# The second norm's row moved to PSUM and the router's product into the shifts' bank, in the first attention stage of a two-layer kernel

**Profile.** How to read it: one execution, slowest core, us unless ns; L and a number is a source line. 1 busy time by engine, 2 the same in 40 slices (tenths; PEclk the granted TensorE clock), 3 DMA queues, 4 the chain that set the end, 5 groups by cost and what they waited for, 6 DMA issues and landing times. The chain is left out here.

```text
span 998.5 us, 25544 instructions
## 1 busy us (share of the span) xinstructions
PE 924.7 (93%) x8820; PEld 717.9 (72%) x8820; DVE 665.4 (67%) x1556; ACT 510.2 (51%) x1013; POOL 563.7 (56%) x718
## 2 busy tenths in 40 slices
PE   4888888889999999999999999869999999999998
PEld 3655566577888666666566666459989988989997
DVE  5999999868777444344444455478999856565653
ACT  3888888733555222222322322245445457666674
POOL 6778888514777399999999930375566201001000
PEclk9999999999999999999999999979999999999999
DMA  6678888679998459766765656344444120211110
GB/s 181 147 177 173 191 202 182 140 232 365 318 343 309 153 164 227 190 199 172 176 123 116 140 110 128 86 124 137 147 138 142 59 94 24 63 45 42 44 53 32
DMA packets 219379, 152.02 MB, mean 152 GB/s; under 512 B 139040, under 2 KB 203904, under 8 KB 217472
## 3 DMA queue, kind: packets, MB, share of 16 engines
q1 hardware_dynamic: 209984, 115.80, 45.9%
q0 software_dynamic: 9280, 34.67, 10.3%
HBM read 70.72 MB, written 48.10 MB: 119 GB/s over the span
## 5 line engine op out<-in xcount | busy, mean ns | idle before, releaser
L177 PE MATMUL Ye<-wm,hT 128*128 x852 | 105.1, 273 | 0.2 <-DVE hT L1271 0.2
L177 PEld LDWEIGHTS Ye<-wm,hT 128*128 128x128 f16 x852 | 83.1, 98 | 24.8 <-issue 1.4
L177 PE MATMUL S<-wm,rows 128*128 x420 | 99.1, 379 | 0.2 <-issue 0.2
L2046 ACT ACTIVATE gf<-H,bup,wdesc 128x256 f32<-128x256 f32 x128 | 71.7, 564 | 53.7 <-DVE g L2019 33.4
L177 PE MATMUL ST<-wm,rows 128*128 x408 | 96.1, 379 | 0.6 <-issue 0.6
L2075 PE MATMUL H<-T6s,wm 128*128 128x256 f16 x768 | 94.0, 273 | 2.6 <-PEq L1483 1.6
L2087 PE MATMUL Y<-wm,g 128*128 128x256 f16 x768 | 93.8, 273 | 1.1 <-DVE g L2019 1.1
L2019 DVE SCALAR_TENSOR_TENSOR g<-gf,g 128x512 f16<-128x512 f32 x64 | 44.3, 693 | 72.0 <-ACT g L2051 72.0
L442 DVE TENSOR_REDUCE nmx<-S 128x8 bf16<-128x1024 f32 x64 | 78.0, 1219 | 12.1 <-PE S L611 11.9
L2075 PEld LDWEIGHTS H<-T6s,wm 128*128 128x128 f16 x768 | 75.0, 98 | 11.9 <-issue 1.9
L2087 PEld LDWEIGHTS Y<-wm,g 128*128 128x128 f16 x768 | 75.0, 98 | 10.2 <-DVE g L2019 1.7
(11 more groups left out here) (301 smaller groups left out, 2358.6 us busy)
## 6 DMA issues: line engine op xcount, KB each, us to landing
stage<-in_L_ffn_W_dram SPq DMA_DIRECT2D x24, 512.0 KB, 7.5
xs_d<-zeros SPq DMA_DIRECT2D x36, 256.0 KB, 3.5
ys_d<-ye SPq DMA_DIRECT2D x71, 128.0 KB, 2.0
bw<-in_L_ffn_up_weights_dram POOLq DMA_DIRECT2D x7, 1024.0 KB, 5.6
bw<-_L_ffn_down_weights_dram POOLq DMA_DIRECT2D x7, 1024.0 KB, 5.6
xb<-in_x_dram SPq DMA_DIRECT2D x16, 256.0 KB, 3.7
cb<-in_ctx_dram SPq DMA_DIRECT2D x16, 256.0 KB, 3.4
x_d<-x SPq DMA_DIRECT2D x32, 128.0 KB, 3.4
```

Of the source, the lines that this page charges most:

```text
L177: last = nc.tensor.matmul(bank, left[:, xp, c, :], wm[:, kind, bass.ds(e, 1), wp, c * width:(c + 1) * width], start=i == 0 and c == 0, sto ...
L2046: nc.scalar.activation(gf[:, q, j, :], H6[b % 4][:, :], ACT.Gelu, bias=bup[:, b:b + 1], scale=wdesc[:, 0:1]).then_inc(s_g6, 1)
```

**Starting point.**

| | kernel before |
|---|---|
| median of 3 runs | 1001.84 us (1000.95 to 1002.04) |
| the profiled execution's own time | 1000.43 us |
| its span | 998.5 us |
| busy over the span: PE, DVE, ACT, POOL | 93%, 67%, 51%, 56% |
| 60 to 80 us: PE, DVE, ACT, POOL busy | 16.56, 18.34, 16.27, 14.76 us of 20 |
| 100 to 120 us | 16.29, 19.69, 17.46, 16.26 us of 20 |
| 140 to 160 us | 16.51, 19.27, 16.88, 16.18 us of 20 |
| share of the 16 DMA engines, 140 to 160 us | 0.91 |

**Reference program.**

```python
x = x + _L0_xattn_ref(_layernorm(x, axis=-1), ctx_1024, ctx_1024)
x = x + _L0_ffn_ref(_layernorm(x, axis=-1), L0_ffn_Wr, L0_ffn_rb, ...)     # mixture of experts, top 2 of 8
x = x + _L1_xattn_ref(_layernorm(x, axis=-1), ctx_1024, L1_xattn_w_cq, ...)
x = x + _L1_ffn_ref(_layernorm(x, axis=-1), L1_ffn_W_exp, ...)

def _L0_xattn_ref(q, k, v):
    ...
    scores = jnp.einsum('bqhd,bkhd->bhqk', qh, kh)
    weights = jax.nn.softmax(scores, axis=-1)
    out = jnp.einsum('bhqk,bkhd->bqhd', weights, vh)

def _L0_ffn_ref(x, Wr, rb, W1, W2, W3, Ws1, Ws2, Ws3):
    ...
    logits = jnp.einsum('bsd,de->bse', x, Wr) * SCALE
    _, idx = jax.lax.top_k(logits + rb, K)
```

**Modification.**

- The second norm's row nf moves from two SBUF buffers to one PSUM buffer, in the bank that held the router's product. The norm of a block now waits until the low half of the block before is written, and VectorE does the low half ahead of the norm.
- The router's product goes to the third quarter of the bank that holds the turned maxima (TM). The shift matmul of a block's first half waits until ScalarE has copied the logits of four blocks before.
- In the opening, the selector is made before the first blocks, the low half of the first two blocks' queries is done by VectorE instead of GpSimd, GpSimd writes the low half of the first keys ahead of the deviations, and ScalarE writes the high half of the second block's queries earlier in its loop.
- The writes of zeros go to the odd blocks 3 to 13 and 17 to 31, and two each to the three turns behind the last block: 20 in this stage instead of 16, and 16 instead of 20 in the next.

```diff
--- before.py
+++ after.py
@@ -188,7 +188,7 @@
         with ExitStack() as ph:
             sb = lambda name, shape, dt=F32: ph.enter_context(nc.sbuf_tensor(name, shape, dt))
             ps_ = lambda name, shape, dt=F32: ph.enter_context(nc.psum_tensor(name, shape, dt))
-            NX, NC, DEEP, LEAD = 8, 6, 4, 5
+            NX, NC, DEEP, LEAD, BY_DVE = 8, 6, 4, 5, 2
             pairs = lambda a, t: a[t:t + 2, :, :].rearrange("t p n -> p t n")
             xb = sb("xb", [P, NX, D])
             cb = sb("cb", [P, NC, D])
@@ -207,17 +207,16 @@
             mv = sb("mv", [P, 4, 2, 2])
             rs = sb("rs", [P, 4, 2, 2])
             wr = sb("wr", [P, C, E])
-            nf = sb("nf", [P, 2, D])
             identh = sb("identh", [P, P], F16)
             identb = sb("identb", [P, P], BF16)
             self_ = stage[:, 3, 0:HP2 * P].rearrange("p (j n) -> p j n", j=HP2)
             selb = sb("selb", [P, HP2, P], BF16)
             O = ps_("O", [P, HP2, P])
-            M = ps_("M", [P, 4 * P])
+            nf = ps_("nf", [P, 2 * D])[:, 0:D]
             T = ps_("T", [P, HH, P], F16)
             TM = ps_("TM", [P, 4, P])
             Ov = O[:, :, :].rearrange("p s (c d) -> p (s c) d", d=2 * DH)
-            Ml = M[:, 0:E]
+            Ml = TM[:, 2, 0:E]
 
             s_wr, s_k0, s_kf = sem("s_wr"), sem("s_k0"), sem("s_kf")
             s_lx, s_lc = sems("s_lx", NX // 2), sems("s_lc", NC // 2)
@@ -231,7 +230,9 @@
             s_mv2, s_h1 = sem("s_mv2"), sem("s_h1")
             s_h1e, s_h1l = sem("s_h1e"), sem("s_h1l")
             s_x1st, s_h1Tst = sems("s_x1st", 2), sems("s_h1Tst", 4)
-            CONSTS, FILLED = 11, NB // 2
+            CONSTS = 11
+            FILLS = {t: 1 for t in range(3, 14, 2)} | {t: 1 for t in range(17, NB, 2)} | {t: 2 for t in range(NB, NB + 3)}
+            FILLED = sum(FILLS.values())
             heads = lambda a: a.rearrange("p (h d) -> p h d", h=NH)
 
             with nc.Block() as block:
@@ -262,9 +263,10 @@
                             sp.dma_start(stage[:, k // 4, q * D:(q + 1) * D], w[c * P:(c + 1) * P, o:o + D]
                                          ).then_inc(s_ws, 16)
 
-                    def fill(t):
-                        if 0 <= t < FILLED:
-                            sp.dma_start(xs_d[2 * P * t:2 * P * (t + 1), :].rearrange("(p a) d -> p a d", a=2),
+                    def fills(t):
+                        first = sum(n for u, n in FILLS.items() if u < t)
+                        for i in range(first, first + FILLS.get(t, 0)):
+                            sp.dma_start(xs_d[2 * P * i:2 * P * (i + 1), :].rearrange("(p a) d -> p a d", a=2),
                                          zeros[:, :, :]).then_inc(s_zero, 16)
 
                     def store_x1(t):
@@ -296,8 +298,7 @@
                         if t >= 0 and t % 2 == 0:
                             load(t + 6)
                         store_x1(t - 1)
-                        if t % 2 == 1:
-                            fill(t // 2)
+                        fills(t)
                         store_h1T(t - 3)
                         turn_rows(t - 2)
                         for k in range(6 * (t + 1), min(PIECES, 6 * (t + 2))):
@@ -322,14 +323,16 @@
 
                     def selectors():
 
+                        pool.wait_ge(s_kf, 1)
                         for g in range(2):
                             rows = slice(g * P // 2, (g + 1) * P // 2)
-                            pool.wait_ge(s_kf, 1)
                             pool.wait_ge(s_k0, 2 + g)
                             G.affine_select(out=self_[rows, :, :], in_=self_[rows, :, :], compare_op=ALU.is_equal,
                                             fill=0.0, base=0, pattern=[[-1, HP2], [0, P]],
                                             channel_multiplier=1).then_inc(s_k0, 1)
 
+                    selectors()
+                    pool.wait_ge(s_k0, 4)
                     pool.wait_ge(s_c, CONSTS)
 
                     def deviations(t):
@@ -388,17 +391,19 @@
                     for t in range(1 - LEAD, NB + 1):
                         residual(t - 1)
                         keys_high(t + 3)
+                        if t == -3:
+                            keys_low(0)
                         deviations(t - 1)
-                        keys_low(t + 3)
+                        if t > -3:
+                            keys_low(t + 3)
                         value_stack(t + 3)
-                        query_rest(t + 3)
-                        if t == -3:
-                            selectors()
-                            pool.wait_ge(s_k0, 4)
+                        if t + 3 >= BY_DVE:
+                            query_rest(t + 3)
 
                 @block.vector
                 def _(dve):
                     V = nc.vector
+                    V.memset(self_[:, :, :], 1.0).then_inc(s_kf, 1)
                     V.memset(qs[:, :, :, 3, :], 0.0).then_inc(s_c, 1)
                     V.memset(ks[:, :, :, 3, :], 0.0).then_inc(s_c, 1)
                     V.memset(va[:, :, :, DH:DH + 1], 1.0).then_inc(s_c, 1)
@@ -434,6 +439,11 @@
                             V.tensor_scalar(xn[:, t % 2, :], xb[:, t % NX, :], mv[:, k, 0, 0:1], rs[:, k, 0, 1:2],
                                             ALU.subtract, ALU.mult).then_inc(s_xn, 1)
 
+                    def query_rest(t):
+                        dve.wait_ge(s_qh, t + 1)
+                        V.tensor_tensor(out=qs[:, t % 2, :, 2, :], in0=heads(xn[:, t % 2, :]),
+                                        in1=qs[:, t % 2, :, 0, :], op=ALU.subtract).then_inc(s_ql, 1)
+
                     def maxima(t, h):
                         if 0 <= t < NB:
                             dve.wait_ge(s_sc, 2 * t + h + 1)
@@ -446,9 +456,9 @@
                         if 0 <= t < NB:
                             k = t % 4
                             dve.wait_ge(s_rs, 2 * (t + LEAD) + 2)
-                            if t >= 2:
-                                dve.wait_ge(s_h1e, t - 1)
-                            V.tensor_scalar(nf[:, t % 2, :], x1[:, t % 2, :], mv[:, k, 1, 0:1], rs[:, k, 1, 1:2],
+                            if t >= 1:
+                                dve.wait_ge(s_h1l, t)
+                            V.tensor_scalar(nf, x1[:, t % 2, :], mv[:, k, 1, 0:1], rs[:, k, 1, 1:2],
                                             ALU.subtract, ALU.mult).then_inc(s_h1, 1)
 
                     def attended(t):
@@ -464,7 +474,7 @@
                     def second_low(t):
                         if 0 <= t < NB:
                             dve.wait_ge(s_h1e, t + 1)
-                            V.scalar_tensor_tensor(h1_at(t)[:, D:2 * D], nf[:, t % 2, :], XS, h1_at(t)[:, 0:D], ALU.mult,
+                            V.scalar_tensor_tensor(h1_at(t)[:, D:2 * D], nf, XS, h1_at(t)[:, 0:D], ALU.mult,
                                                    ALU.subtract).then_inc(s_h1l, 1)
 
                     def router_weights():
@@ -486,19 +496,21 @@
                                                    ALU.mult, ALU.subtract).then_inc(s_ws, 1)
 
                     input_stats(0)
-                    V.memset(self_[:, :, :], 1.0).then_inc(s_kf, 1)
                     dve.wait_ge(s_c, CONSTS)
                     for t in range(1 - LEAD, NB + 2):
-                        if t == -1:
+                        if t == -2:
                             selector()
+                        if t == 0:
                             router_weights()
                         maxima(t + 1, 0)
                         second_stats(t - 1)
                         normed(t + 3)
                         maxima(t + 1, 1)
+                        second_low(t - 2)
                         second_norm(t - 1)
-                        second_low(t - 2)
                         input_stats(t + LEAD)
+                        if t + 3 in range(BY_DVE):
+                            query_rest(t + 3)
                         attended(t)
                         shared_weights(t - 4)
                     dve.wait_ge(s_sl, 1)
@@ -532,7 +544,7 @@
                     def second_high(t):
                         if 0 <= t < NB:
                             act.wait_ge(s_h1, t + 1)
-                            A.mul(h1_at(t)[:, 0:D], nf[:, t % 2, :], XS).then_inc(s_h1e, 1)
+                            A.mul(h1_at(t)[:, 0:D], nf, XS).then_inc(s_h1e, 1)
 
                     def router(t):
                         if 0 <= t < NB - LATE_ROWS:
@@ -561,6 +573,8 @@
                         if t == -2:
                             act.wait_ge(s_wr, 16)
                             A.mul(wrp[:, HI, :, :], wr[:, :, :], WS).then_inc(s_wr, 1)
+                        if t == -2:
+                            query_high(1)
                         exponents(t, 1)
                         turned_queries(t + 2)
                         router(t - 4)
@@ -569,7 +583,8 @@
                         second_high(t - 2)
                         exponents(t + 1, 0)
```

(5 more changed lines are left out.)

**Effect.** Change in run time: -0.55%.

| | before | after |
|---|---|---|
| median | 1000.97 us (6 runs) | 996.25 us (6 runs) |
| ratio of the times | | 0.9945, 95% interval 0.9927 to 0.9962 |
| span of the profiled execution | 998.5 us | 994.9 us |
| first maxima of blocks 1, 18 and 31 start at | 20.68, 121.20, 193.76 us | 17.57, 113.73, 186.92 us |
| product of the last rows with the router's weights starts at | 208.40 us | 203.34 us |

The change is faster by 4.7 us by the medians, which is 0.5%; the interval of the ratio allows 0.4 to 0.7%. Blocks are numbered from 0. The stage that was changed ends up to 7 us earlier; then part of it is lost again.

What follows compares the result with a forecast made beforehand. The prediction took VectorE to set the pace in the attention stage. From 1001.8 us it took 5 for the loop and 2.5 for the opening, giving 994.3 us, range 987 to 1001.

Steps and rivals of the forecast that it cites:

- the opening: First blocks: VectorE does the second block's low half of queries several us earlier, selector leaves GpSimd's busiest stretch; 2.5 us survive.
- the steady blocks: Attention loop, 27 blocks: 0.1 to 0.3 us a block gained, 3 to 8 us in all, taken as 5.
- VectorE's saving: Second norm's row in PSUM: some 0.5 us a block less on VectorE, about 14 us over 27 blocks, most not arriving.
- The first term: Low half of the second norm's row on VectorE, 808 ns before: some 0.4 us a block less.
- the step that failed: Second norm itself on VectorE, 538 ns before: 0.13 us a block less with its row in PSUM.
- The new wait: Shift matmul waits for ScalarE's logits copy: starts about 2.1 us after the scores instead of 1.90; loop 5.6 to 5.8 us.
- the lower bound: Loop of 2.1 + 3.5 = 5.6 us a block, if the 0.51 us of idle before the next scores shrinks to nothing.
- The other step that failed: A block of the loop takes about 5.9 us before the change, from score matmuls at 143.05 and 148.96 us.
- The zero writes behind the last block: End of the stage: last transposes perhaps 0.5 us later; four writes fewer in the next stage give about as much back.
- The likeliest way to a slower time: DMA idle stays and a 0.2 us wait adds 5 us over 27 blocks: ends at 1005 us; chance of slower 0.09.

Runs made afterwards that it cites:

- the wait alone: Kernel before with only the router's product moved to the shifts' bank and the shift's wait for the logits' copy: 1002.39 us beside 1001.23, ratio 1.0010.

**Why the forecast of the sign and the size held, and which of its terms did not.**

The forecast was 994.3 us, 7.5 us less than the 1001.8 measured by then: 2.5 us from the opening and 5 from the steady blocks, where VectorE's saving was to be cut down by a new wait. Measured were 996.25 us, 4.7 us less than the 1000.97 us of the kernel before in the same set of runs. **The main causes are two.** The reordered opening brings the second block 3.1 us forward (20.68 to 17.57 us); with the old opening put back the kernel took 1000.39 us. And the second norm's low half takes 415 instead of 808 ns on VectorE, which sets the pace up to block 17; with the row back in SBUF and nothing else changed it took 999.9 us. Each of the two is worth about 4 us (4.1 and 3.7); together they are more than 4.7 us because the end of the stage and the blocks from 18 on give part back.

**The opening** was right in kind and a little too small: 2.5 us were expected to survive and 3.1 us were there at the second block. With the old opening put back, the last block's maxima start 4.1 us later, so nothing takes the gain up within the stage.

**VectorE's saving** was put at 0.5 us a block: 0.4 from the low half and 0.13 from the norm. The first term is right (808 - 415 = 393 ns). The second is the step that failed: the norm takes 547 ns with its output in PSUM whatever GpSimd does, where it took 0.40 us in SBUF undisturbed and 538 ns on average; and with one buffer it waits 0.11 us for the low half in front of it. What is left is 393 - 9 - 110 = 274 ns, and blocks 7 to 17 shrank from 5.88 to 5.63 us. So nearly all that was left reached these blocks, and the new wait does not limit them: with ScalarE's copy of the logits moved ahead they stayed at 5.63 or 5.64 us.

The Trainium skill, "VectorE: DVE Perf Modes", section "Why PSUM operands drop a tier", says that a PSUM operand takes away the mode in which one tensor goes through both read ports, so that 32-bit data run at one element a cycle. The trace agrees: 0.55 us with the row in PSUM, against 0.41 us for the same operation on the first norm's row in SBUF. The same step of 0.13 us shows where the PSUM operand is read: a TENSOR_SCALAR of 128x256 float32 with constants takes 0.29 us within SBUF, in the routing, and 0.42 us where it reads the experts' product from PSUM. The Trainium skill, "GPSIMD Engine Reference", section "1. Specifications", says that GpSimd shares its SBUF interfaces with VectorE and that they contend where VectorE has two SBUF inputs. That agrees too: the low half took 0.83 us beside GpSimd's value copy and 0.42 us at 192.10 us, where GpSimd was idle. With one input in PSUM it takes 0.41 to 0.42 us beside GpSimd's low half of the keys, and with the row put back in SBUF it took 0.69 us beside the same work.

**The new wait** was forecast to close the loop at 5.6 to 5.8 us, and it does, at 5.61 us: with ScalarE's copy of the logits moved ahead of its copy of the turned queries, most late blocks fell to 5.33 to 5.38 us and the kernel to 993.3 us. That the lower bound was hit so closely is in part luck: it was added up from 2.1 us from scores to shift and 3.5 us from shift to scores, and measured were 2.35 and 3.26 us. The other step that failed is where the forecast applied it. It took 5.9 us for every block before the change, from one late block that was long by an idle stretch of TensorE; but from block 18 on VectorE has no shared weight to split, and a block already took 5.55 us in half of the cases. There the change gains nothing and loses 0.05 us a block: block 18 starts 7.5 us earlier than before and block 31 only 6.8. Of the 7.5 us, 1.1 are no gain of the change: in the profile of before, two blocks ran longer at 61 to 74 us (6.37 and 6.51 us; the granted clock was 0.57 from 68 to 72 us). No other trace has them there, but three others have such a pair at blocks 22 and 23 (6.09 to 6.61 us), and the changed kernel's trace has none. Without this pair the steady blocks gained some 2.6 us in the traces (6.8 - 3.1 - 1.1), where 5 us were forecast.

The Trainium skill, "PSUM — Partial Sum Buffer", section "PSUM bank collisions raise a hardware error", says that two engines must not use one bank in the same quadrant of partitions at once, reads included. That is the reason for the wait; no run here left it out, so no run shows what happens without it.

**The zero writes behind the last block** were put at 0.5 us, to be won back by fewer of them in the next stage. In the trace they cost far more at once: with them TensorE's idle stretch at the end of the stage grew from 1.74 to 3.52 us, and the products behind it ran at a granted clock of 0.50, 5.28 us instead of 2.78. The lead over the kernel before fell from 6.8 us to 2.8. About 1.8 us of it came back by itself in the next stage, 1.4 of them because TensorE waited 2.5 us for VectorE's routing work there and not 3.9. With these writes taken out the clock stayed at 1.00 and the next stage's first down product came 3.6 us earlier, but the whole kernel took 995.1 us, which its interval does not tell from the changed kernel.

**The likeliest way to a slower time**, that the DMA's idle time stays and the wait comes on top of it in every block, did not happen: the 0.51 us of idle ahead of the scores that it was built on stood ahead of the first scores in only 4 blocks of the kernel before between 60 and 180 us (0.35 to 1.19 us, 2.6 us in all), and in none of the changed kernel.

**Left open.** Behind the shared expert the granted clock fell to 0.50 again in the changed kernel (340 to 342 us), and not in the kernel before, and the lead shrank from 4.6 us at the last down product to 3.4 at the experts' first down product. It fell at the same work with the row in SBUF, with the logits first, without the late zero writes and with the wait alone too (there from 344 to 350 us), and not with the old opening. The kernel with the wait alone has neither the new row nor the new zero writes, so these aren't needed for it; no run isolates what decides it. The new places of the zero writes within the loop, and the single edits of the opening, were not tried one by one either.

**What to carry to other kernels.**

Before counting a saving for all turns of a loop, compare the turns: here an extra 0.41 us of work on the same engine in some blocks decided whether the saving or the new wait counted. Measure a block on the engine that closes the loop: by VectorE's maxima the blocks seemed to take 5.55 or 5.71 us where TensorE's shifts came every 5.61 to 5.62 us. A row that one engine writes and reads again is cheaper in PSUM for the reader, where GpSimd works beside it, and not for the writer; and a shared bank brings a wait, which can be free if the other reader's small copy goes first in its queue. Transfers issued in front of a stage's end cost more than their issue time if TensorE idles on it, but look in the next stage for a wait that gives it back before counting it.

**What the runs showed of the hardware that I had not expected.**

- A norm of 128x256 float32 from SBUF into PSUM took 0.55 us in each of the 22 cases between 60 and 180 us, with GpSimd busy or idle beside it; into SBUF the shortest of the kernel before took 0.40 us, and most beside GpSimd 0.52 to 0.56.
- ScalarE read the same row from PSUM in 403 ns and from SBUF in 429 ns.
- Two idle stretches of TensorE at the same place had different ends: after 1.74 us the granted clock was still 1.00, after 3.52 us it was 0.50 for about 5 us. The fall doesn't come at once every time: with the old opening the same 3.52 us ended at 207.48 us, the clock was still 1.00 from 206 to 208 us and 0.50 from 210 to 212 us, and the 24 products took 4.16 us.
- A VectorE TENSOR_SCALAR of 128x256 float32 within SBUF took 0.29 us with constants (t) and 0.41 us with the mean and the factor read from tiles (n). With one side in PSUM each takes 0.13 to 0.14 us more (ye and nf). Groups of the kernel after, over its whole span:

```profile
L937 DVE TENSOR_SCALAR t<-oh 128x256 f32<-128x256 f32 x1 | 0.3, 293 | 0.0
L2024 DVE TENSOR_SCALAR n<-x,mv,rs 128x256 f32<-128x256 f32 x28 | 10.2, 408 | 0.9 <-POOL rs L1979 0.7 <-issue 0.2
L1312 DVE TENSOR_SCALAR ye<-Ye 128x256 f32<-128x256 f32 x71 | 30.1, 424 | 39.8 <-PE Ye L177 39.8
L461 DVE TENSOR_SCALAR nf<-x,mv,rs 128x256 f32<-128x256 f32 x32 | 17.5, 547 | 3.3
```
